# Choosing experts chunk by chunk, shared experts first, and the first expert weights split before the last norm

## The diff under test

The choice is made for one chunk at a time, in 20 portions on VectorE. The portions of the first chunk stand ahead of the experts; those of the next chunk stand behind one expert each of the chunk at work, from its third expert on. The two halves of the shared expert come first in each chunk, and their weight rows are ones read from an input array, not from the stored choice. Router products go to one PSUM bank per chunk, and each chunk has its own exponential, transposes and store. The expert buffers move to SBUF that the lighter cross attention does not use, so the first two gate and up weights and the first down weight are loaded during it, rounded on ScalarE between its last tile and its norm, and subtracted on GpSimd. The loop over chunks is written out on all engines.

```diff
+    cursor[0] = after_q
     e_wgu = sb("e_wgu", [128, 2, 2 * D])
...
-        def load_routing(c, e, j):
+        def load_routing(c, row, e, j):
             sp.wait_ge(e_upr.sem, e_upr.at(NEX * c + e - 1))
-            sp.dma_start(e_tw[:, j, :], rw_dram[e, bass.ds(CHUNK * c, CHUNK)].partition_broadcast(128)
-                         ).then_inc(e_tld[j].sem, 16)
+            sp.dma_start(e_tw[:, j, :], row.partition_broadcast(128)).then_inc(e_tld[j].sem, 16)
+
+        def keep_choice(c):
+
+            cols = slice(CHUNK * c, CHUNK * c + CHUNK)
+            sp.wait_ge(r_te.sem, r_te.at(c + 1))
+            sp.dma_start(rw_dram[:, cols], r_wt[:, cols]).then_inc(r_st.sem, 16)
 
         def load_chunk(c, last):
 
-            with sp.Fori(0, NEX // 2 - 1) as i:
-                for j in range(2):
-                    e = 2 * i + j
-                    load_routing(c, e, j)
-                    load_gate_up(NEX * c + e + 2, e + 2, j)
-                    load_down(NEX * c + e + 1, e + 1, 1 - j)
+
+            cols = slice(CHUNK * c, CHUNK * c + CHUNK)
+            for e in range(2):
+                load_routing(c, a["c_ones"][e, cols], e, e)
+                load_gate_up(NEX * c + e + 2, e, e)
+                load_down(NEX * c + e + 1, 0 if e else NE + 1, 1 - e)
+            if c == 0:
+                keep_choice(0)
+            sp.wait_ge(r_st.sem, r_st.at(16 * (c + 1)))
+            for lo, hi in ((1, NEX // 2 - 2), (NEX // 2 - 2, NEX // 2 - 1)):
+                with sp.Fori(lo, hi) as i:
+                    for j in range(2):
+                        e = 2 * i + j
+                        load_routing(c, rw_dram[e - 2, cols], e, j)
+                        load_gate_up(NEX * c + e + 2, e, j)
+                        load_down(NEX * c + e + 1, e - 1, 1 - j)
+                if lo == 1 and not last:
+                    keep_choice(c + 1)
             for j in range(2):
                 e = NEX - 2 + j
-                load_routing(c, e, j)
+                load_routing(c, rw_dram[e - 2, cols], e, j)
                 if not last:
-                    load_gate_up(NEX * c + e + 2, j, j)
+                    load_gate_up(NEX * c + e + 2, NE + j, j)
                 if not (last and j == 1):
-                    load_down(NEX * c + e + 1, (e + 1) % NEX, 1 - j)
-
-        sp.wait_ge(xt_rdy.sem, xt_rdy.at(6 * NT))
-        load_gate_up(0, 0, 0)
-        load_gate_up(1, 1, 1)
-        load_down(0, 0, 0)
-        sp.wait_ge(r_te.sem, r_te.at(NCH))
-        sp.dma_start(rw_dram, r_wt[:]).then_inc(r_st.sem, 16)
-        sp.wait_ge(r_st.sem, r_st.at(16))
-        with sp.Fori(0, NCH - 1) as c:
-            load_chunk(c, False)
-        load_chunk(NCH - 1, True)
+                    load_down(NEX * c + e + 1, NE if j else NE - 1, 1 - j)
+
+        load_gate_up(0, NE, 0)
+        load_gate_up(1, NE + 1, 1)
+        load_down(0, NE, 0)
+        for c in range(NCH):
+            load_chunk(c, c == NCH - 1)
...
+        def choose(c, part):
+
+            ts = slice(TPC * c, TPC * c + TPC)
+            one = lambda t: t[:, ts]
+            quad = r_sb[:, ts, :].rearrange("p t (g e) -> p (t g) e", e=4)
+            f2 = lambda t: t[:, ts].rearrange("p t g -> p (t g)")
+            f3 = lambda t: t[:, ts].rearrange("p t g e -> p (t g) e")
+            c3 = lambda t: t[:, ts].rearrange("p t g e -> p t (g e)")
+            t0 = TPC * c
+            if part == 0:
+                if c == 0:
+                    dve.wait_ge(r_ex.sem, r_ex.at(1))
+                else:
+                    dve.wait_ge(r_ex.sem, r_ex.at(NCH))
+                step(v.tensor_scalar(f2(r_s), f2(r_m), 1.0, None, ALU.add))
...
+            elif part <= 16:
+                for t in range(t0 + 2 * (part - 15), t0 + 2 * (part - 15) + 2):
+                    v.max(r_top[:, t, :], r_m[:, t, :]).then_inc(ch.sem, ch.one())
+                dve.wait_ge(ch.sem, ch.all())
+                for t in range(t0 + 2 * (part - 15), t0 + 2 * (part - 15) + 2):
+                    v.match_replace(r_m2[:, t, :], r_top[:, t, :], r_m[:, t, :], NEG).then_inc(ch.sem, ch.one())
+                dve.wait_ge(ch.sem, ch.all())
+            elif part == 17:
+                step(v.tensor_scalar(one(r_m2), one(r_m2), NEG / 2, None, ALU.is_lt))
+                step(v.tensor_tensor(one(r_m), one(r_m2), one(r_s), ALU.mult))
+            elif part == 18:
+                step(v.tensor_reduce(one(r_den), one(r_m), AX.X, ALU.add))
+                step(v.reciprocal(one(r_rden), one(r_den)))
+                step(v.tensor_scalar(one(r_rden), one(r_rden), ROUTED_SCALE, None, ALU.mult))
+            else:
+                v.tensor_tensor(one(r_m2), one(r_m), one(r_rden).unsqueeze(2).broadcast_to([TILE, TPC, NE]), ALU.mult
+                                ).then_inc(r_sel.sem, 1)
+
+        for part in range(ROUTE_PARTS):
+            choose(0, part)
...
         def chunk(c, last):
 
             expert(NEX * c + 1, 1)
-            with dve.Fori(1, NEX // 2) as i:
+            if not last:
+                for part in range(ROUTE_PARTS):
+                    expert(NEX * c + 2 + part, part % 2)
+                    choose(c + 1, part)
+            with dve.Fori(1 if last else 1 + ROUTE_PARTS // 2, NEX // 2) as i:
                 for j in range(2):
                     expert(NEX * c + 2 * i + j, j)
...
+            if layer == 1 and stages == 6:
+                gate_up_leading(0, 0)
+                gate_up_leading(1, 1)
+                down_leading(0, 0)
             norm(4 + layer)
...
-        gate_up_leading(0, 0)
-        gate_up_leading(1, 1)
-        down_leading(0, 0)
-        act.wait_ge(r_mm.sem, r_mm.at(1))
-        nc.scalar.activation(r_m[:].rearrange("p a b -> p (a b)"), ps[0:TILE, 4, :], ACT.Exp, scale=-1.0
-                             ).then_inc(r_ex.sem, 1)
-        for c in range(NCH):
+            act.wait_ge(r_mm.sem, r_mm.at(c + 1))
+            nc.scalar.activation(r_m[:, TPC * c:TPC * c + TPC, :].rearrange("p a b -> p (a b)"), ps[0:TILE, 4 + c, 0:TPC * NE],
+                                 ACT.Exp, scale=-1.0).then_inc(r_ex.sem, 1)
+        def choice_out(c):
             act.wait_ge(r_tr.sem, r_tr.at(c + 1))
-            copy(r_wt[0:NE, CHUNK * c:CHUNK * c + CHUNK], ps[0:NE, 4 + c, 0:CHUNK]).then_inc(r_te.sem, 1)
-        with act.Fori(0, NCH - 1) as c:
-            with act.Fori(0, NEX // 2) as i:
+            copy(r_wt[0:NE, CHUNK * c:CHUNK * c + CHUNK], ps[0:NE, 7, 0:CHUNK]).then_inc(r_te.sem, 1)
+
+        choice_out(0)
+        for c in range(NCH - 1):
+            with act.Fori(0, NEX // 2 - 2) as i:
+                for j in range(2):
+                    expert(NEX * c + 2 * i + j, j)
+            choice_out(c + 1)
+            with act.Fori(NEX // 2 - 2, NEX // 2) as i:
                 for j in range(2):
                     expert(NEX * c + 2 * i + j, j)
             outputs_out(c)
...
+        gate_up_rest(0, 0)
+        gate_up_rest(1, 1)
+        down_rest(0, 0)
+
 
         pool.wait_ge(xt_rdy.sem, xt_rdy.at(6 * NT))
 
-        pool.wait_ge(r_mm.sem, r_mm.at(1))
         for c in range(NCH):
+            pool.wait_ge(r_mm.sem, r_mm.at(c + 1))
...
-                ins = mm(ps[0:TILE, 4, NE * t:NE * t + NE], x_feat[:, k, TILE * t:TILE * t + TILE], r_w[:, k, :],
-                         start=k == 0, stop=k == KD - 1)
-        ins.then_inc(r_mm.sem, 1)
+                ins = mm(ps[0:TILE, 4 + t // TPC, NE * (t % TPC):NE * (t % TPC) + NE], x_feat[:, k, TILE * t:TILE * t + TILE],
+                         r_w[:, k, :], start=k == 0, stop=k == KD - 1)
+            if t % TPC == TPC - 1:
+                ins.then_inc(r_mm.sem, 1)
...
+        def turn_choice(c):
+
+            pe.wait_ge(r_sel.sem, r_sel.at(c + 1))
+            if c:
+                pe.wait_ge(tail_used.sem, tail_used.at(5 * NT + TPC * (c - 1)))
+            else:
+                pe.wait_ge(r_ex.sem, r_ex.at(NCH))
+            take_waits()
+            for s in range(TPC):
+                ins = nc.tensor.transpose(ps[0:NE, 7, TILE * s:TILE * s + TILE], r_m2[:, TPC * c + s, :],
+                                          ident[0:TILE, 0:TILE])
+            ins.then_inc(r_tr.sem, 1)
+
         pe.wait_ge(e_xl.sem, e_xl.at(1))
         gate_up(0, 0, 0)
         gate_up(0, 1, 1)
-        pe.wait_ge(r_sel.sem, r_sel.at(1))
-        for c in range(NCH):
-            for s in range(TPC):
-                ins = nc.tensor.transpose(ps[0:NE, 4 + c, TILE * s:TILE * s + TILE], r_m2[:, TPC * c + s, :],
-                                          ident[0:TILE, 0:TILE])
-            ins.then_inc(r_tr.sem, 1)
-
+        turn_choice(0)
...
+            if not last:
+                turn_choice(c + 1)
+            if c == 0:
+                pe.wait_ge(e_xl.sem, e_xl.at(NCH))
```

More of the change, by code:

```diff
@@ L60, in at @@
         return count + self.credit
+ROUTE_PARTS = 20
 class Chain:
@@ L262, in build @@
     r_rden = sb("r_rden", [TILE, NT])
-    r_wt = sb("r_wt", [NEX, T])
+    r_wt = sb("r_wt", [NE, T])
     cursor[0] = phase_base
```

(83 more changed lines are left out.)

## The program it belongs to

```python
logits = x @ router_w
scores = sigmoid(logits)
grouped = (scores + router_bias).reshape(T, 8, 4)
group_scores = top2(grouped).sum(-1)
keep = top4_groups(group_scores)
masked = where(keep, grouped, 0).reshape(T, 32)
index = top8(masked)
w = scores[index]
w = w / w.sum(-1) * 2.5
routed = sum over the 8 of w * ((silu(x @ w_gate[e]) * (x @ w_up[e])) @ w_down[e])
shared = (silu(x @ sw_gate) * (x @ sw_up)) @ sw_down
out = layernorm(x + routed + shared)
```

## The kernel as it stood

| | |
|---|---|
| three runs, median (lowest to highest) | 2834.22 us (2830.03 to 2835.85) |
| the profiled execution: its time, its span | 2836.31 us, 2834.5 us |
| TensorE busy, share of the span | 2496.5 us, 88% |
| VectorE | 1638.8 us, 58% |
| ScalarE | 1228.7 us, 43% |
| GpSimd | 1437.9 us, 51% |
| mean granted TensorE clock | 0.929 of full speed |

### Profiler output for the unedited kernel

One profiled execution on the slowest core, in us unless ns is written; L12 is line 12 of the kernel. 1 busy time (PEld: TensorE's weight loads), 2 busy tenths in 40 slices (PEclk: granted clock), 3 DMA queues, 4 the chain that ended last, 5 costly groups with the idle time before them and its releaser, 6 DMA issues. The chain is left out here.

```text
span 2834.5 us, 52921 instructions
## 1 busy us (share of the span) xinstructions
PE 2496.5 (88%) x16744; PEld 1647.1 (58%) x16744; DVE 1638.8 (58%) x2550; ACT 1228.7 (43%) x2370; POOL 1437.9 (51%) x1198
## 2 busy tenths in 40 slices
PE   4257999799999999999999989899888679999997
PEld 1113666455555555555555745677666568888886
DVE  3897777545555555555555233566545556566665
ACT  3112222355555555555554021344344356666644
POOL 0452555566666666666665100344255246565664
PEclk8566999799999999999999999999789679999999
DMA  3352110000000000000000200000000045555554
GB/s 72 88 136 66 32 30 26 27 15 18 17 20 23 17 17 20 23 17 17 20 23 10 71 0 0 3 0 0 1 1 0 10 127 166 149 164 152 164 161 135
DMA packets 101385, 144.64 MB, mean 51 GB/s; under 512 B 19109, under 2 KB 76021, under 8 KB 101334
## 3 DMA queue, kind: packets, MB, share of 16 engines
q1 hardware_dynamic: 101334, 143.96, 18.0%
HBM read 134.14 MB, written 2.31 MB: 48 GB/s over the span
## 5 line engine op out<-in xcount | busy, mean ns | idle before, releaser
L1053 ACT ACTIVATE b_pt<-ps 125x448 f32<-125x448 f32 x768 | 393.8, 547 | 407.6 <-PE ps L1601 387.2
L1318 POOL TENSOR_TENSOR b_sum<-b_pt 125x448 f32<-125x448 f32 x384 | 432.8, 1147 | 241.7 <-PE ps L1626 223.8
L706 DVE TENSOR_REDUCE b_mx<-ps 128x1 f32<-128x500 f32 x672 | 401.9, 669 | 226.5 <-PE ps L1585 226.5
L1617 PE MATMUL ps<-b_pt,b_kvr 125*64 125x448 f32 x1536 | 331.0, 551 | 12.9 <-ACT q_ctx L929 12.9
L1599 PE MATMUL ps<-q_all,b_khi 128*125 (+1 forms) x768 | 300.5, 391 | 28.0 <-ACT b_pt L1053 25.5
L1601 PE MATMUL ps<-b_q,b_klo 128*125 128x448 f32 x768 | 281.1, 366 | 0.0
L1417 POOL TENSOR_TENSOR e_gulo<-e_wgu,e_guhi 128x512 fp32r<-128x512 f32 x136 | 191.7, 1410 | 175.3 <-ACT e_guhi L929 173.6
L1585 PE MATMUL ps<-b_khi,b_q 96*128 96x500 f32 x672 | 255.3, 431 | 3.7 <-DVE b_klo L700 3.7
L1876 PE MATMUL ps<-e_xhi,e_guhi 128*128 (+1 forms) x544 | 202.0, 371 | 10.4 <-issue 10.4
L700 DVE TENSOR_TENSOR b_klo<-ps,b_khi 64x375 fp32r<-64x375 f32 x128 | 69.9, 546 | 235.0 <-ACT b_khi L929 233.1
L1876 PE MATMUL ps<-e_xhi,e_gulo 128*128 (+1 forms) x544 | 201.7, 371 | 0.0
(11 more groups left out here) (240 smaller groups left out, 4939.7 us busy)
## 6 DMA issues: line engine op xcount, KB each, us to landing
e_wgu<-in_W_exp SPq DMA_DIRECT2D x136, 256.0 KB, 2.8
e_tw<-route_rows SPq DMA_DIRECT2D x136, 224.0 KB, 3.4
e_wd<-in_W_exp SPq DMA_DIRECT2D x136, 128.0 KB, 2.5
b_kv<-in_ctx SPq DMA_DIRECT2D x32, 375.0 KB
m_bb<-bc_rows SPq DMA_DIRECT2D x16, 672.0 KB, 6.5
m_cc<-bc_rows SPq DMA_DIRECT2D x16, 672.0 KB, 4.6
b_rrep<-b_rec SPq DMA_DIRECT2D x256, 28.0 KB, 1.8
a_wq<-in_Wq SPq DMA_DIRECT2D x16, 128.0 KB, 2.1
```

The source lines that it names most:

```text
L706: v.tensor_reduce(b_mx3[:, j, k // 3, k % 3:k % 3 + 1], ps[:, k % 3, 0:4 * KP], AX.X, ALU.max).then_inc(b_mxd.sem, 1)
L1053: nc.scalar.activation(b_pt[:, c % 4, CHUNK * g:CHUNK * g + CHUNK], ps[0:KP, 3 + (2 * c + g) % 3, 0:CHUNK], ACT.Exp).then_inc(b_exp.sem, 1)
L1318: ins = p.tensor_tensor(b_sum[:, half], b_pt[:, 2 * u % 4, half], b_pt[:, 2 * u % 4 + 1, half], ALU.add)
L1617: ins = mm(ps[64 * g:64 * g + 64, 6, 0:CHUNK], b_kvr[:, c, :], b_pt[:, c % 4, CHUNK * g:CHUNK * g + CHUNK], start=c == 0, stop=c == KC - 1 ...
```

## Expected

TensorE was taken to bound the last block, with the winnable time at the hand-over. From 2834 us, 34 won there and 5 given back among the experts made 2805 us, range 2796 to 2819.

## Measured

Faster: a run takes 0.72% less time than it did.

The changed kernel takes 2812.85 us (median of five runs, 2808.23 to 2818.75) against 2834.22 us (five runs, 2829.14 to 2838.33): a ratio of 0.9928, 95% interval 0.9908 to 0.9947. The span of its profiled execution is 2811.1 us, 23.4 less than before.

The account below looks back on a forecast made before the run.

Parts of the forecast that it names:

- Hand-over, forecast 34 us won: Between router and first down product: early weights, one chunk's choice and shared experts first bring it from 2292.01 to about 2257.
- One chunk's choice, forecast 8 us, done by 2247: At the hand-over on VectorE: about a quarter of 29.4 us, started after a quarter of the router, off the path.
- forecast 5 of 12 us: Among the experts: three chunks' choices on VectorE, even-expert portions about 4 us per chunk in the cycle; 5 charged for slack.
- portions behind every other expert run beside a table load on ScalarE and are free: Among the experts: portions behind odd experts cost nothing beside the 1.28 us load; those behind even ones lie in the cycle.
- 34 won, 5 given back: Whole kernel: about 34 us gained at the hand-over, less 5 us for choices among the experts, giving 2805 us.
- hidden the first store: At the hand-over: shared experts need no stored choice, so store and read-back hide behind them, but for about 1 us.
- a fixed part of the cycle: Among the experts: VectorE-ScalarE cycle with a 1.28 us table load nearly fills TensorE's 7.5 us for two experts.
- The strongest way to a slower kernel: Among the experts: 60 portions at 0.65 us each delay experts and drop TensorE's clock; kernel ends at 2839; slower chance 0.02.

Follow-up runs that it names:

- a run with the same hand-over: Changed kernel with the store moved behind the next two experts' loads and portions 3 to 18 left out for three chunks: 2786.08 us, ratio 0.9827.

## Looking back

### Why the prediction was right in direction, and 8 us too low

The forecast was 2834 - 34 + 5 = 2805 us, within 2796 to 2819. Measured were 2812.85 us, in the range. The main cause of the gain is what it said: the experts no longer wait until experts are chosen for all four chunks. With the choice of all four put back ahead of them the kernel took 2829.30 us. What the forecast missed is a store that blocks a queue, 18.5 us, and what writing out the loops gives, 6.7 us for ScalarE's alone. These two omissions partly cancel, and that the number fell within the range owes something to that: with the store out of the way the same kernel took 2794.40 us, below the range.

- *Hand-over, forecast 34 us won.* From the router's first product to the first down product it took 58.76 us before and 21.99 after; 36.8 us won. Of these, 2.3 are no part of the change: the router's products took 9.13 us in this trace, at a higher granted clock, and 12.13 in the trace of a run with the same hand-over, where the distance is 24.32 us. Like for like 34.4 us are won. With the choice of all four chunks put back ahead of the experts, and all else of the change kept, the distance is 49.87 us at the slow router, 25.6 more; that makes the choice by chunks the part that carries it. The other two parts carry little: weights loaded late again cost 2.8 us of the distance like for like (2816.35 us for the kernel, not distinguishable from 2812.85), the store of the choice put ahead of the first experts 4.7 us of it (2813.53 us).
- *One chunk's choice, forecast 8 us, done by 2247.* It took 14.9 us and ended at 2249.95, largely because single small operations of VectorE lasted as long as the GpSimd subtraction beside them, 1.1 to 2.1 us instead of 0.2 to 0.3; where all four choices stood ahead, the last two, made after those subtractions, took 9.0 us each. The step failed in size, yet cost little: TensorE's two gate and up products lasted until 2248.66, and it then idled 1.44 us for the transposes.
- *Given back by the choices that now lie among the experts, in 20 portions each on VectorE, forecast 5 of 12 us.* With 16 of the 20 portions left out for three chunks, and the store moved, the kernel took 2786.08 us against 2794.40, and the stretches where the portions lie 300.38 us against 308.72: 8.3 us. Without any portion, in the run with all choices ahead, they took 300.06 us against 309.06 in the changed kernel. So 8 to 9 us: the charge was 3 to 4 us too small. Its reason, that portions behind every other expert run beside a table load on ScalarE and are free, had no ground after the first chunk, where no table loads are left; there, with the store moved, experts beside portions took 3.7 to 4.0 us (one 4.63) behind odd and even experts alike, instead of 3.67.
- *The step that failed is the sum "34 won, 5 given back": it has no term for the later stores.* The store of the next chunk's choice waits for a copy that ScalarE makes behind expert 29 (counted from 0, of 34 in a chunk); SyncE takes its DMAs in order, so it was held 7.5 us in the first chunk, and the routing row and weights of the experts behind came late. TensorE idled 4.06, 3.69 and 3.20 us, and its mean granted clock was 0.68, 0.50 and 0.66 in the 5 us behind them. With the store moved behind the loads of experts 30 and 31, and nothing else changed, the kernel took 2794.40 us: this one line costs 18.5 us, 17.4 of them by the traces in the stretches of those two experts. The forecast had hidden the first store and looked no further.
- *The sum also has no term for the loops written out.* Table loads on ScalarE fell from 51 to 15. With the loop over chunks written out on ScalarE alone, the kernel before took 2828.56 us, 6.7 less, and its experts 8.7 us less. The forecast took the table load as a fixed part of the cycle.

The account, by the traces, of the experts' time from 524.05 to 538.30 us (+14.25): stores +17.4, portions +8.3 to +9.0, ScalarE's loop written out -8.7, and -2.7 at the chunk boundary on VectorE. That makes 14.3 to 15.0, nearer than single traces can be trusted, since the second expert of a chunk alone varies by 1.6 us. The last term is read from traces: from the first of VectorE's four residual additions at a boundary to the next expert's product it takes 4.28, 4.07 and 3.69 us in the kernel before, and 3.13 us three times in the changed one; TensorE's wait there falls with it, and with ScalarE's loop alone written out the three figures stay as they were (4.29, 4.07 and 3.69). VectorE's loop over chunks was written out too, but that this is the reason was not isolated. Timeline of the kernel before, and of the changed one, at the first boundary:

```profile
2424.57 0.41 DVE L547 SCALAR_TENSOR_TENSOR x_tok<-x_tok,ps 112x256 f32 x1
...
2428.85 0.62 DVE L899 TENSOR_TENSOR e_up<-ps,e_tw 128x448 f32<-128x448 f32 x1 [0.28 <-issue]
```

```profile
2393.65 0.41 DVE L561 SCALAR_TENSOR_TENSOR x_tok<-x_tok,ps 112x256 f32<-112x256 f32 x1
...
2396.78 0.61 DVE L936 TENSOR_TENSOR e_up<-ps,e_tw 128x448 f32<-128x448 f32 x1
```

The strongest way to a slower kernel, that every portion breaks the cycle and lowers the clock, 39 us, did not come about; the mechanism (gap, then lower clock) did, behind the stores.

### What to carry to other kernels

When work moves off the head of a loop into it, follow every queue it touches, not only the engine it lies on: a DMA issue with a late wait, put in a queue that is served in order, delays all loads behind it, and belongs behind the loads that the next steps need. Price small operations with what the neighbouring engine does at that time. And look for what a rewritten loop changes by itself, here the table loads; one run with that part alone separates it from the idea.

### What was not expected of the hardware

While GpSimd subtracts two SBUF tensors, a VectorE operation of 64 elements can last nine times as long: at the hand-over of the changed kernel one took 0.23 us, the next of the same size 2.10 us, beside a GpSimd operation of 2.10 us.

```profile
2238.66 0.23 DVE L882 TENSOR_TENSOR r_hi<-r_sb 112x64 f32<-112x64 f32 x1
...
2238.72 2.10 POOL L1473 TENSOR_TENSOR e_xlo<-x_feat,e_xhi 128x896 fp32r<-128x896 f32 x1 [0.24 <-PE ps L1909]
2238.81 2.10 DVE L884 TENSOR_TENSOR r_lo<-r_sb 112x64 f32<-112x64 f32 x1
```

The Trainium skill, "GPSIMD Engine Reference", section "1. Specifications", says that GpSimd shares its SBUF interfaces with VectorE and that VectorE instructions with two SBUF inputs contend there; these rows agree.

A table load stood in every second expert of a loop that uses only silu and copy, although these two alternate without any load in the fourth chunk of the same kernel: 51 loads with the chunk loop rolled, 17 and 15 with it written out, the remaining ones all in the chunk entered behind an exponential. That what the loop is entered with decides it is inferred from these counts, and no run tests it alone. Each load took 1283 ns. The Trainium skill, "ScalarE: Activation LUTs", section "What ACT_TABLE_LOAD costs", has the same 1283 ns and about 1380 ns of drain with it; of a drain this trace shows nothing, the load at 2251.23 starts 0.02 us behind the copy before it and the silu starts 0.02 us after its end.
